# One multiplication for each quad of edges, over 128 folded nodes, with masked additions into two blocks

## The chip, the cores and the metric

The kernel runs on one core of a Trainium2 chip. The metric is the device time of one execution in microseconds (us). A core has five engines that run side by side, each with its own order of instructions: TensorE (PE, matrix multiplication), VectorE (DVE), ScalarE (ACT), GpSimd (POOL, which here issues the gathers and scatters) and SyncE (SP, which issues the plain transfers). They meet only at semaphores.

## What is computed

A layer of a graph network and a layer of routed experts, over 6250 nodes of 256 features and 100000 edges that are sorted by destination:

```python
xn = layernorm(x)
summed = segment_sum(xn[src], dst, n)            # one row for each node
deg = segment_sum(ones, dst, n)
agg = summed / maximum(deg, 1)
out = concatenate([xn, agg]) @ weight            # 512 x 256
x = x + out / norm(out) + bias
h = layernorm(x)                                 # then a router picks one of 8 experts
y = relu(h @ w1[e] + b1[e]) @ w2[e] + b2[e]      # with a capacity for each expert
x = x + y * gate
```

The change touches only the first two lines of sums, `segment_sum`.

## The kernel before

**Blocks, quads, visits.** The nodes lie in 49 blocks of 128, the accumulator `acc` holds 257 columns for each block (256 sums and the degree). The edges are cut into 196 quads of 512 (4 x 128). For a quad, GpSimd gathers 4 times 128 rows of the normalised `xn_d` into four slots of `ring`, which has eight slots, so two quads are in flight. VectorE builds a selection `sel` of 4 x 128 x 128 zeros and ones (L1130: column m is one where the edge's destination is node m of the block), TensorE multiplies it with the four gathered tiles into `ps_q` (L831), and VectorE adds `ps_q` to the block's columns of `acc` (L1139). One such round is a *visit*. Since edges are sorted, a quad has destinations in one block or in two; a quad that lies across the boundary of two blocks is visited twice, each visit with a selection, a multiplication and an addition of its own. The first and last block of each quad stand in a table, `qtab`, from which TensorE (`load_quad`) and VectorE (end of `turn`) load them into registers; the number of visits is kept in registers too, and the waits count by it.

**Trips.** 49 trips of four quads each make the main loop (8, 1 and 40 of them in three loops). Each trip t also carries one node block through the layer: transposes, the linear layer, norm, routing. From trip 9 on half of an expert's chunk goes along with each trip (`up_half`, `down_half`). On TensorE the pieces of this work are laid by hand between the matmuls of the quads (`plan`). VectorE's order in a trip is `turn` 0, routing, `turn` 1, result of a chunk, `turn` 2, new row and its slot, `turn` 3, next node; `turn(t, k)` waits for a finished visit, selects for the next and adds the finished one. `turn(t, 0)` also waits for ScalarE to have read the block that it prepares.

**GpSimd.** Its order in a trip is sixteen gathers (L499), then the dispatch of a node block's rows (L513). A gather waits for its slot to be free (`ring_free`, raised by the last visit's matmul on that slot) and, for every second quad, for its indices.

**Before the loop.** The rows of x come in by seven groups. VectorE takes statistics (`stats`), ScalarE makes the reciprocal roots and normalises six blocks of each group, VectorE the seventh, SyncE stores each group to `xn_d`, and the first gather waits for the last store (`xn_out`). In between, `edge_lists` (L1004 to L1013) reduces the destinations to the quads' first and last blocks, TensorE transposes the lists, ScalarE copies them to `dst_t` and `src_t`, and `quad_table` (L1018) makes `qtab`.

**After the loop.** Three more node blocks and the chunks that are left, with no gathers of edges; it is untouched by the change, apart from the last addition.

The core of the loop on VectorE, before:

```python
dve.wait_ge(visit_done, dve.snap(n) + 2)
select(..., (k + 1) % 2, ...)
add((k + 1) % 2, dve.snap(pending, ...))
dve.load(ends_of[k % 2], qtab[0:1, ds(t * QS + k + 2, 1), :])
```

## Time and profile before

| what | value |
| --- | --- |
| median of 3 runs | 1327.61 us (1324.6 to 1328.43) |
| the profiled execution's own time | 1327.24 us |
| its span, first to last instruction | 1325.1 us |
| mean granted TensorE clock | 0.901 of full speed |
| TensorE busy | 1040.3 us, 79% |
| GpSimd busy | 880.9 us, 66% |
| VectorE busy | 667.0 us, 50% |
| ScalarE busy | 469.4 us, 35% |

The profile is of one execution. Busy time counts instructions that do work; loads of registers, branches and semaphore operations are not counted, and neither is the time in which the issue of a DMA is made ready ahead of the instruction's own span. A gather on GpSimd is counted for the time in which it is issued, not until its rows land. Each group of instructions also has the idle time of its engine just before them, and what ended most of it ("issue" where no event explains it). Matmuls in float32 show as two records each. The span has three parts: up to about 62 us the prologue, to about 1160 us the loop, and then the tail.

### The profile page before, as it was taken

What the parts mean: (1) busy time and instruction counts of PE and PEld (TensorE: products, weight loads), DVE (VectorE), ACT (ScalarE), POOL (GpSimd) and SP (SyncE); (2) the same over time, 40 slices, a digit from 0 to 9 for tenths busy, and PEclk for the clock granted to TensorE, in tenths of its full rate; (3) what the DMA queues carried; (4) which work ended last, traced back from release to release, by engine and by line L of the source; (5) the groups of instructions that cost most, each with busy time, mean ns of one, the idle gap of its engine ahead of it and who ended that gap; (6) DMA issues with size and microseconds to landing.
All of it is one profiled execution on the core that took longest, in us unless ns stands there. A gap on an engine that the chain in (4) does not pass through costs nothing.

```text
span 1325.1 us, 25304 instructions
## 1 busy us (share of the span) xinstructions
PE 1040.3 (79%) x4275; PEld 760.1 (57%) x4276; DVE 667.0 (50%) x2809; ACT 469.4 (35%) x1500; POOL 880.9 (66%) x928
## 2 busy tenths in 40 slices
PE   1077677788989898888888988898888888867785
PEld 1055565566666665666566656666666565644553
DVE  8634334454555455545554555455545554544442
ACT  2522222233333334333433343333334432445442
POOL 3176767777777777777777777777777777754200
PEclk9988867788988899989998899988989998988998
DMA  7687787644444444444343444344344443443111
GB/s 243 207 254 242 220 245 230 199 122 122 133 123 120 127 131 121 120 119 130 115 120 115 125 117 119 114 128 118 111 123 122 118 119 116 118 112 99 48 41 36
DMA packets 107270, 180.26 MB, mean 136 GB/s; under 512 B 19979, under 2 KB 77504, under 8 KB 107248
## 3 DMA queue, kind: packets, MB, share of 16 engines
q0 software_dynamic: 43184, 112.04, 29.3%
q1 hardware_dynamic: 64064, 68.01, 17.0%
q14 instruction: 18, 0.15, 0.0%
q8 instruction: 4, 0.07, 0.0%
HBM read 149.47 MB, written 35.60 MB: 140 GB/s over the span
## 4 chain that ended last, share of the span: by engine, by line
PE 43%; DVE 14%; issue 13%; DMA 10%; DVEq 10%; ACT 7%; ACTq 1%; POOL 1%; SPq 0%; POOLq 0%
PE ps_q L831 25%; PE ps_a L886 7%; DMA ring<-xn_d,idx 6%; PE ps_y L915 4%; DVEq L1177 3%; PE ps_a L873 3%; DMA b_b<-in_L_ffn_b 2%; DVEq L1202 2%; PE ps_b L929 2%; DVE acc L1139 2%; DMA out<-ys 2%; DVEq L1181 1%; ACT xl L727 1%; PE ps_h L898 1%; ACT hid_t L719 1%
## 5 line engine op out<-in xcount | busy, mean ns | idle before, releaser
L499 POOL DMA_INDIRECT ring<-xn_d,idx x784 | 773.0, 986 | 307.2 <-issue 172.8
L831 PE MATMUL ps_q<-ring,sel 128*128 128x257 f32 x1952 | 605.3, 438 | 112.4 <-issue 45.7
L831 PEld LDWEIGHTS ps_q<-ring,sel 128*128 128x128 f32 x1952 | 384.0, 215 | 236.2 <-issue 98.1
L1130 DVE SCALAR_TENSOR_TENSOR sel<-lane,block,dst_t 128x512 f32<-128x512 bf16 x245 | 184.3, 752 | 446.7 <-PE ps_q L837 159.0
L886 PE MATMUL ps_a<-gw_sb,cat_t 128*128 128x256 f32 x416 | 129.5, 442 | 9.3 <-ACT cat_t L660 9.3
L727 ACT ACTIVATE xl<-row 128x256 f32<-128x256 f32 x52 | 31.2, 600 | 280.3 <-DVE row L1276 280.3
L915 PE MATMUL ps_y<-w_sb,hid_t 128*128 x496 | 120.3, 388 | 6.6 <-ACT hid_t L719 6.6
L898 PE MATMUL ps_h<-w_sb,hid_t 128*128 x204 | 102.1, 624 | 6.3 <-ACT hid_t L665 6.3
L886 PEld LDWEIGHTS ps_a<-gw_sb,cat_t 128*128 128x128 f32 x416 | 87.5, 223 | 31.4 <-ACT cat_t L660 10.1
L915 PEld LDWEIGHTS ps_y<-w_sb,hid_t 128*128 128x128 f32 x496 | 90.1, 190 | 23.8 <-issue 9.2
L1139 DVE TENSOR_TENSOR acc<-acc,ps_q 128x257 f32 x245 | 101.9, 416 | 3.0 <-PE ps_q L837 3.0
L513 POOL DMA_INDIRECT disp_d<-sent,slot x53 | 54.9, 1036 | 47.2 <-DVEq L1202 32.0
L740 ACT ACTIVATE cat_t<-ps_a 128x512 f32<-128x512 f32 x49 | 29.3, 597 | 156.0 <-PE ps_a L873 156.0
L719 ACT ACTIVATE hid_t<-ps_t,b_t 128x128 f32<-128x128 f32 x248 | 69.0, 371 | 27.4 <-PE ps_t L906 27.4
L923 PE MATMUL ps_a<-ident,xl 128*128 128x128 f32 x104 | 23.0, 303 | 60.8 <-ACT xl L727 60.8
L698 ACT ACTIVATE xl<-ps_a 128x256 f32<-128x256 f32 x52 | 19.9, 383 | 120.8 <-PE ps_a L886 120.8
L521 POOL DMA_INDIRECT out<-ys x12 | 11.8, 986 | 73.2 <-DVEq L1202 72.0
L898 PEld LDWEIGHTS ps_h<-w_sb,hid_t 128*128 128x128 f32 x204 | 35.3, 193 | 38.9 <-issue 34.1
L923 PEld LDWEIGHTS ps_a<-ident,xl 128*128 128x128 f32 x104 | 10.7, 144 | 75.4 <-ACT xl L727 75.2
L929 PEld LDWEIGHTS ps_b<-gatew_sb,cat_t 128*128 128x128 f32 x212 | 36.9, 229 | 24.2 <-ACT cat_t L732 19.7
L713 ACT ACTIVATE hid<-ps_h 128x512 f32<-128x512 f32 x51 | 30.4, 596 | 54.6 <-PE ps_h L898 54.6
L873 PE MATMUL ps_a<-ident,cat 128*128 128x128 f32 x208 | 47.5, 373 | 0.0
(200 smaller groups left out, 1184.1 us busy)
## 6 DMA issues: line engine op xcount, KB each, us to landing
w_sb<-in_L_ffn_w SPq DMA_DIRECT2D x32, 512.0 KB
ring<-xn_d,idx POOLq DMA_INDIRECT x784
disp_d<-hid SPq DMA_DIRECT2D x8, 1040.0 KB, 7.3
xb<-in_x SPq DMA_DIRECT2D x51, 128.0 KB
out<-row SPq DMA_DIRECT2D x51, 128.0 KB
xn_d<-w_sb SPq DMA_DIRECT2D x6, 896.0 KB
w_sb<-in_x SPq DMA_DIRECT2D x5, 896.0 KB, 11.9
ys<-disp_d SPq DMA_DIRECT2D x32, 130.0 KB, 2.1
```

The lines of the kernel that those rows point to most:

```text
L499: pool.indirect_dma_start(ring[:, (k % 2) * TQ + j, 0:D], None, xn_d[:, :], bass.IndirectOffsetOnAxis(ap=idx[:, k * TQ + j:k * TQ + j + 1] ...
L513: pool.indirect_dma_start(disp_d[:, :], bass.IndirectOffsetOnAxis(ap=slot[0:rows, 0:1], axis=0), sent[0:rows, :], None, bounds_check=EX * ...
L719: done = act.activation(hid_t[:, j, :], ps_t[:, j, :], ACT.Relu, bias=b1_t[:, ds(e * JF + j, 1)])
L727: act.activation(xl[:, :], row[:, 0:D], ACT.Identity, scale=row[:, C_RSTD:C_RSTD + 1], bias=row[:, C_OFF:C_OFF + 1]).then_inc(xl_ready, 1)
L831: mm = pe.matmul(ps[:, 0:AW], sel[:, s, j, :], ring[:, (k % 2) * TQ + j, 0:AW], start=(j == 0), stop=(j == TQ - 1), skip_group_check=True)
L873: last_ = pe.transpose(ps_a[:, k, :], cat[:, k * P:(k + 1) * P], ident[:, :])
L886: last_ = pe.matmul(ps_a[:, 0:KD, :], cat_t[:, k, :], gw_sb[:, k, :], start=(k == 0), stop=(k == 2 * KD - 1))
L898: last_ = pe.matmul(to[:, :], xc_t[:, k, :], w1_sb[:, k, ds(expert() * F + h * 512, 512)], start=(k == 0), stop=(k == KD - 1))
L915: last_ = pe.matmul(ps_y[:, 0:D], hid_t[:, j, :], w2_sb[:, j, ds(expert() * D, D)], start=(j == 0), stop=(j == JF - 1))
L929: last_ = pe.matmul(ps_b[:, D + 2 * EX:D + 3 * EX], cat_t[:, k, :], gatew_sb[:, k, :], start=(k == 0), stop=(k == KD - 1))
L1130: dve.scalar_tensor_tensor(out=sel[:, s, :, :], in0=lane[:, :].rearrange("p (j m) -> p j m", j=1).to_broadcast((P, TQ, P)), scalar=block0[ ...
L1139: dve.tensor_tensor(to, to, ps_q[s][:, 0:AW], ALU.add).then_inc(acc_done, 1)
```

## The change

Each quad now has one window of 128 nodes of its own. It begins at the quad's first node, rounded down to a multiple of 32, and its nodes are folded onto the 128 columns: node n has column n mod 128, whichever of the two blocks it lies in. So a quad is multiplied once. When the sums are added, a mask over the partitions splits them: the columns from the first group of 32 on belong to the first block, those below it to the next. The second, masked addition runs only for a quad that reaches into the next block. Only should a quad reach beyond its window, further windows are made in a separate pass before the loop (`extra_windows`, on four engines), guarded by a number that the prologue computes.

What moves with it: the edge lists' preparation gains operations on VectorE (`edge_lists`, `quad_windows`) and on GpSimd (the folding of the destinations); the sources are transposed before the destinations; `quad_table` is made after group 3 instead of after group 0; TensorE no longer loads a quad's ends and no longer waits for additions (`acc_done`), since a visit is counted by the trip and the quad alone; in `turn` the addition comes before the selection.

```diff
@@ GpSimd, before the gathers
+            pool.wait_ge(qbase, 1)
+            for h in range(2):
+                low = dst_i.bitcast(FP32)[0:QH, h * QE:(h + 1) * QE]
+                full = dst_f[0:QH, h * QE:(h + 1) * QE]
+                pool.tensor_scalar(low, dst_i[0:QH, h * QE:(h + 1) * QE], qlo[0:QH, h:h + 1], float(-P),
+                                   ALU.is_lt, ALU.mult)
+                pool.tensor_scalar(full, full, qfirst[0:QH, h:h + 1], None, ALU.subtract).then_inc(pool_step, 1)
+                pool.wait_ge(pool_step, 3 + h)
+                pool.tensor_tensor(full, full, low, ALU.add).then_inc(dst_folded, 1)
             pool.wait_ge(xn_out, 16 * (NG + 2))
...
+                pool.wait_ge(qtab_ready, 1)
+                pool.sem_inc(pool_turn, 1)
+                pool.load([v_end], ends[0:1, 2:3])
+                pool.reg_mov(v, 1)
+                with pool.While(lambda: pool.snap(v) < pool.snap(v_end)):
...
@@ TensorE
-            def quad(t, k, between):
-                pe.reg_mov(b, ends_of[0])
-                with pe.While(lambda: pe.snap(b) < pe.snap(ends_of[1])):
-                    pe.wait_ge(sel_ready, pe.snap(n) + 2)
-                    pe.wait_ge(acc_done, pe.snap(n) + 2)
-                    visit(t, k, (k + 1) % 2, False)
...
+            def quad(t, k, between):
+                ps = ps_q[k % 2]
+                pe.wait_ge(sel_ready, t * QS + k + 1)
                 for j in range(TQ):
                     pe.wait_ge(gathered[(k % 2) * TQ + j], 16 * (2 * t + k // 2 + 1))
...
@@ VectorE, edge_lists and quad_windows
+                dve.tensor_scalar(dst_i[0:QH, :], dst_i[0:QH, :], P - 1, None, ALU.bitwise_and)
+                dve.drain()
+                dve.tensor_scalar(qgi[0:QH, :], qmi[0:QH, :], 7, None, ALU.logical_shift_right)
+                dve.tensor_scalar(qsi[0:QH, :], qmi[0:QH, 0:2], P - GN, None, ALU.bitwise_and)
+                dve.drain()
+                dve.tensor_scalar(qfirst[0:QH, :], qgi[0:QH, 0:2], float(P), None, ALU.mult)
+                dve.tensor_copy(qlo[0:QH, :], qsi[0:QH, :])
+                dve.drain().then_inc(qbase, 1)
...
@@ VectorE, the loop
+            def add_part(sums, part, b, first):
+
                 to = acc[:, ds(b * AW, AW)]
-                dve.tensor_tensor(to, to, ps_q[s][:, 0:AW], ALU.add).then_inc(acc_done, 1)
...
+                dve.scalar_tensor_tensor(out=to, in0=sums[:, 0:AW], scalar=mask[:, part, ds(first, 1)], in1=to,
+                                         op0=ALU.mult, op1=ALU.add)
...
+            def add(s):
+                first, group = pending[s]
+                b = dve.snap(first, min_val=0, max_val=NB - 1)
+                add_part(ps_q[s], 0, b, dve.snap(group, min_val=0, max_val=GB - 1))
+                with dve.While(lambda: dve.snap(group) > 0):
+                    add_part(ps_q[s], 1, dve.snap(dve.snap(first) + 1, min_val=0, max_val=NB - 1),
+                             dve.snap(group, min_val=0, max_val=GB - 1))
+                    dve.reg_mov(group, 0)
...
+                dve.wait_ge(visit_done, t * QS + k + 1)
+                add(s)
+                selection(dve.snap(t * QS + k + 1, min_val=0, max_val=NQ), s, 0).then_inc(sel_ready, 1)
+                dve.load(pending[s], qtab[0:1, ds(t * QS + k + 1, 1), :])
```

## Rows read from the trace of the kernel before

**Rows 1.** The page, busy us of each engine, share of the span, instructions.
```profile
PE 1040.3 (79%) x4275; PEld 760.1 (57%) x4276; DVE 667.0 (50%) x2809; ACT 469.4 (35%) x1500; POOL 880.9 (66%) x928
```

**Rows 2.** The page, the chain that ended last, by engine.
```profile
PE 43%; DVE 14%; issue 13%; DMA 10%; DVEq 10%; ACT 7%; ACTq 1%; POOL 1%; SPq 0%; POOLq 0%
```

**Rows 3.** Groups: count, busy us, mean ns of one, idle before, its releasers.
```profile
L499 POOL DMA_INDIRECT ring<-xn_d,idx x784 | 773.0, 986 | 307.2 <-issue 172.8
L831 PE MATMUL ps_q<-ring,sel 128*128 128x257 f32 x1952 | 605.3, 438 | 112.4 <-issue 45.7
...
L1130 DVE SCALAR_TENSOR_TENSOR sel<-lane,block,dst_t 128x512 f32<-128x512 bf16 x245 | 184.3, 752 | 446.7 <-PE ps_q L837 159.0
...
L1139 DVE TENSOR_TENSOR acc<-acc,ps_q 128x257 f32 x245 | 101.9, 416 | 3.0 <-PE ps_q L837 3.0
```

**Rows 4.** GpSimd in order of time: start, length, [idle before, releaser].
```profile
281.48 0.95 POOL L499 DMA_INDIRECT ring<-xn_d,idx  x1 [0.30 <-issue]
282.73 0.95 POOL L499 DMA_INDIRECT ring<-xn_d,idx  x1 [0.30 <-PE ps_q L831]
```

**Rows 5.** GpSimd in order of time: loop's start, some dispatches, loop's end.
```profile
61.57 1.07 POOL L499 DMA_INDIRECT ring<-xn_d,idx  x1 [46.20 <-DMA xn_d<-w_sb]
...
88.53 1.04 POOL L513 DMA_INDIRECT disp_d<-sent,slot  x1 [0.30 <-issue]
...
256.28 1.09 POOL L513 DMA_INDIRECT disp_d<-sent,slot  x1 [0.30 <-issue]
...
278.87 1.02 POOL L513 DMA_INDIRECT disp_d<-sent,slot  x1 [0.31 <-PE ps_q L831]
...
1142.34 1.02 POOL L513 DMA_INDIRECT disp_d<-sent,slot  x1 [0.30 <-issue]
...
1158.52 0.95 POOL L499 DMA_INDIRECT ring<-xn_d,idx  x1 [0.30 <-issue]
1164.46 3.86 POOL L529 DMA_DIRECT2D ring<-res_d  x7 [3.67 <-PE ps_q L831]
```

**Rows 6.** The gathers' group from 63 to 280 us, then from 280 to 1140.
```profile
L499 POOL DMA_INDIRECT ring<-xn_d,idx x147 | 143.9, 979 | 61.2 <-issue 30.3 <-PE ps_q L831 28.8 <-ACT idx L628 1.5
...
L499 POOL DMA_INDIRECT ring<-xn_d,idx x623 | 615.3, 988 | 195.1 <-issue 139.8 <-PE ps_q L831 45.0 <-ACT idx L628 10.4
```

**Rows 7.** GpSimd's waits for TensorE, 63 to 280, 280 to 1140: total, times, longest.
```profile
POOL ring L499 <- PE ps_q L831: 28.8, 45, 2.4
...
POOL ring L499 <- PE ps_q L831: 45.0, 138, 0.9
```

**Rows 8.** TensorE in order of time, three stretches of the ring's matmuls.
```profile
166.58 1.22 PE L831 MATMUL ps_q<-ring,sel 128*128 128x257 f32 x2 [1.55 <-issue]
...
527.70 1.92 PE L831 MATMUL ps_q<-ring,sel 128*128 128x257 f32 x4
...
535.69 1.90 PE L831 MATMUL ps_q<-ring,sel 128*128 128x257 f32 x8
```

**Rows 9.** Windows: us; PE, PEld, DVE, ACT, POOL busy; clock, DMA share, GB/s.
```profile
63.00:280.00 217.00, 158.01 (x574) 118.62 (x574) 89.68 (x360) 52.19 (x180) 153.28 (x156) 0.81 0.73 223
280.00:1140.00 860.00, 743.68 (x3151) 549.40 (x3152) 452.29 (x1883) 313.99 (x1036) 653.38 (x661) 0.91 0.42 121
```

**Rows 10.** Prologue in order of time, VectorE, and GpSimd's cast.
```profile
19.75 1.20 DVE L1005 TENSOR_REDUCE w_sb<-w_sb 98x2 f32<-98x1024 f32 x1
...
30.48 0.58 DVE L1018 CAST qtab<-ps_b 1x392 int16<-1x392 f32 x1 [0.43 <-issue]
...
35.78 0.17 DVE L1089 SCALAR_TENSOR_TENSOR w_sb<-w_sb 128x14 f32<-128x14 f32 x1 [1.49 <-ACT w_sb L599]
...
10.78 1.04 POOL L483 CAST w_sb<-w_sb 98x1024 f32<-98x1024 int32 x1 [1.87 <-DMA w_sb<-in_src]
```

**Rows 11.** ScalarE in order of time, its first reciprocal roots.
```profile
24.98 0.31 ACT L597 ACTIVATE w_sb<-w_sb,eps_t 128x14 f32<-128x14 f32 x1 [22.91 <-DVE w_sb L1081]
```

**Rows 12.** Waits of the whole span: VectorE before L1190, total, times, longest.
```profile
DVE sm L1190 <- issue: 32.3, 51, 0.9
```

**Rows 13.** Windows, columns as in rows 9.
```profile
523.00:527.00 4.00, 2.12 (x10) 1.37 (x11) 1.08 (x4) 2.88 (x9) 3.08 (x4) 1.00 0.32 93
527.00:531.00 4.00, 4.00 (x15) 3.10 (x14) 2.99 (x18) 1.18 (x4) 3.09 (x4) 0.57 0.38 112
```

More of the change, by code:

```diff
@@ L27 @@
 PAD_DST = 16383
+GN = 32
+GB = P // GN
 XG = 7
@@ L471, in _ @@
             pool.memset(xb[:, :], 0.0)
+            pool.memset(mask[:, 0, :], 1.0)
+            pool.memset(mask[:, 1, :], 0.0).then_inc(pool_step, 1)
+            pool.wait_ge(pool_step, 2)
+            for g in range(1, GB):
+                pool.memset(mask[0:g * GN, 0, g:g + 1], 0.0)
+                pool.memset(mask[0:g * GN, 1, g:g + 1], 1.0)
             pool.iota(lane[:, :], [[1, P]], base=0, channel_multiplier=0, allow_small_or_imprecise_dtypes=True)
@@ L629, in gather_rows, with extra_windows @@
                                src_t[:, ds(t * QS + half * 2, 2), :], ACT.Copy).then_inc(idx_ready, 1)
+            def extra_windows():
+                v, v_end = (act.alloc_register(m) for m in ("window", "window_end"))
+                act.wait_ge(qtab_ready, 1)
+                act.load([v_end], ends[0:1, 2:3])
+                act.reg_mov(v, 1)
+                with act.While(lambda: act.snap(v) < act.snap(v_end)):
+                    with act.Fori(0, NQ) as q:
+                        act.wait_ge(extra_added, q + 1)
+                        act.activation(idx[:, 0:TQ].rearrange("p (q j) -> p q j", j=TQ), src_t[:, ds(q, 1), :], ACT.Copy
+                                       ).then_inc(extra_idx, 1)
+                    act.wait_ge(extra_added, NQ + 1)
+                    act.reg_mov(v, v_end)
+            extra_windows()
             gather_rows(0, 0)
@@ L823, in _, with extra_windows @@
             pe.wait_ge(qtab_ready, 2)
-            def visit(t, k, s, final, between=()):
-                ps = ps_q[s]
+            def extra_windows():
+                v, v_end, i = (pe.alloc_register(m) for m in ("window", "window_end", "extra"))
+                pe.load([v_end], ends[0:1, 2:3])
+                pe.reg_mov(v, 1)
+                pe.reg_mov(i, 1)
+                with pe.While(lambda: pe.snap(v) < pe.snap(v_end)):
+                    with pe.Fori(0, NQ) as q:
+                        pe.reg_mov(v, 1)
+                        with pe.While(lambda: pe.snap(v) < pe.snap(v_end)):
+                            pe.wait_ge(extra_sel, pe.snap(i))
+                            pe.wait_ge(extra_in, 16 * TQ * (q + 1))
+                            for j in range(TQ):
+                                mm = pe.matmul(ps_q[0][:, 0:AW], sel[:, 0, j, :], ring[:, j, 0:AW],
+                                               start=(j == 0), stop=(j == TQ - 1))
+                            mm.then_inc(extra_visit, 1)
+                            pe.reg_add(i, i, 1)
+                            pe.reg_add(v, v, 1)
@@ L945, in steps @@
                     return run
-                plan = [[steps((prev, gate), (up_half, load_expert), (quads, load_quad, 1)),
+                plan = [[steps((prev, gate), (up_half, load_expert)),
                          steps((node, cat_transposes)),
@@ L954, in trip @@
                          steps((up_half, up, 0), (down_half, down, (0, 1, 2, 3)))],
-                        [steps((quads, load_quad, 3)),
+                        [steps(),
                          steps(),
```

190 lines of the change are left out of this document (110 added, 80 removed).

## The prediction, made before the changed kernel was run

> **What bounds the kernel now.** I read the busy times first. TensorE leads with 1040.3 us, GpSimd has 880.9 us, VectorE 667.0 us [rows 1], and the chain that ended last names TensorE for 43% and GpSimd for 1% [rows 2]. Read so far, TensorE paces the kernel, and the 49 multiplications that the change takes out (245 selections against 196 quads [rows 3]) would all come off the end. So the next view is GpSimd's own order of work, since it issues every gather of the loop. There each gather is issued for 0.94 to 0.95 us, then come 0.30 us, then the next: one every 1.25 us [rows 4]. The reader should see that the 0.30 us stand there whatever is named as the releaser; it is the least gap, not a wait. The busy share hides it: 784 gaps of 0.30 us are 235 us that count as idle. With its own minimum counted, GpSimd is full.
>
> How full is worked out for the stretch of the loop. The first gather starts at 61.57, the last ends at 1158.52 + 0.95 = 1159.47, which is 1097.9 us [rows 5]. Idle time ahead of all gathers is 307.2 us [rows 3]; of it 46.2 us lie before the first one [rows 5] and 783 x 0.30 = 234.9 us are the least gap. That leaves 26 us in which GpSimd truly waited for a free slot of the ring; the gap is printed rounded, so some 3 us of these are rounding, and I count 23. By stretch: from 63 to 280 it is 61.2 - 147 x 0.30 = 17 us, from 280 to 1140 it is 195.1 - 623 x 0.30 = 8 us [rows 6]. The waits of GpSimd agree: 28.8 us in 45 waits for TensorE in the first stretch, a mean of 0.64; 45.0 us in 138 in the second, a mean of 0.33, next to nothing above the 0.30 [rows 7]. So from trip 9 on TensorE and GpSimd go at the same pace, with GpSimd at its floor. The floor of a trip is 16 gathers x (0.986 + 0.30) plus a dispatch of 1.04 + 0.30 = 21.9 us, and the trips between the dispatches at 278.87 and 1142.34 take 863.5 / 39 = 22.1 us [rows 3, 5].
>
> **The change part by part.**
>
> *Fewer multiplications.* 49 visits of 8 TensorE passes (4 float32 matmuls, each recorded twice) go. Eight passes in a row took 1.90 us at the full clock [rows 8]; over all visits it is 605.3 / 245 = 2.47 us [rows 3]. TensorE sheds about 49 x 2.47 = 121 us, 2.5 us a trip. VectorE sheds 49 selections of 0.752 us. What is late next is the gather issue. Only the 23 us of true waiting can come off the loop. How much of them does? In trips 1 to 7 a trip takes (256.28 - 88.53) / 7 = 24.0 us [rows 5], 2.1 above the floor, and the visit taken out is worth 2.5; but in this stretch the DMA engines are 73% busy and the clock stands at 0.81 [rows 9], so I leave 2.5 us there, and 0.5 later. Gain: 23 - 3 = 20 us.
>
> *The per-quad bookkeeping.* TensorE no longer loads the quad's ends, nor waits for the earlier addition. In the first stretch a gap of 1.55 us that no releaser explains stands where that load is (166.58, behind the gate's matmuls) [rows 8]. I price its removal at nothing, as GpSimd's floor covers it; it helps TensorE get to that floor. GpSimd's gather code in the loop is unchanged.
>
> *Masked additions.* Before there were 245 additions of 0.416 us; now there are 196, and one more for each quad that straddles two blocks, 48 or 49 with 49 blocks, so again some 245. They become three-operand operations with a mask. The nearest rows are the addition, 0.416, and the selection of 512 columns in the same form, 0.752 [rows 3]. The addition is 257 wide and reads PSUM, so I take 0.42 to 0.50. The addition now stands ahead of the next selection, so TensorE gets its selection some 0.5 us after the earlier visit ends (1 us for a straddling quad), but that is the selection of the quad after the one being multiplied, a whole quad ahead. Cover: TensorE's work on the quad between, about 5 us. If that cover were gone the cost would be 196 x 0.5 = 98 us, but every quad would have to wait. Price: nothing.
>
> *The prologue.* VectorE's edge lists gain a bitwise operation over 98x1024 integers ahead of the second group's statistics. Nearest rows: a reduction of that size, 1.20 us, and GpSimd's cast of it, 1.04 us [rows 10]. With two more tiny steps I take +1.3 us (bounds 0.8 and 2). This is on the path: ScalarE stood waiting 22.91 us for just those statistics [rows 11] and worked nearly without pause until the last group, whose store releases the first gather. The window arithmetic (some ten tiny operations, about 1.7 us) sits where VectorE waits 1.49 us for ScalarE [rows 10], so it is nearly covered; the table (0.58 us [rows 10]) moves to a later group with slack. The order of the lists' transposes is turned so that the sources go first; GpSimd's six folding operations, of half the cast's size, take 3 to 6 us and have some 5 us before ScalarE wants the second copy. If this is short, ScalarE stands still for up to 3 us: the upper bound of the prologue is 5 us.
>
> *The guard for further windows.* Each engine loads a number from memory, compares it and jumps over a loop that should run no time. On GpSimd this stands after the wait for the stored rows and before the first gather, so it is exposed. The trace has no such load on GpSimd; the nearest is VectorE's load before its operation of L1190, 32.3 us in 51 waits, 0.63 us [rows 12]. With the jump I take 0.9 us; the bounds are 0.4 and 3 us.
>
> *Behind the loop.* After 1159.47 nothing changes but the last masked additions. TensorE ends its last quad on the landing of the last gathers, and GpSimd waits 3.67 us for it [rows 5]: landing time, which stays. Price: nothing.
>
> *The length of a gather.* The mean is 0.986 where the shortest is 0.95: 28 us in all. What lengthens them is not settled by these rows; I leave it as it is, with 5 us either way.
>
> Sum: the profiled execution took 1327.24 us. 1327.2 - 20 + 1.3 + 0.9 = 1309.4 us. The median is 0.4 us above the profiled time, so the forecast is 1310 us.
>
> **The rivals.**
>
> *The clock of TensorE falls and TensorE becomes the pace (ends slower).* From 280 to 1140 TensorE is busy 743.7 us at a clock of 0.91 [rows 9]: over 38.8 trips this is 19.2 us a trip, or 17.4 us at the full clock, with 3.0 us idle. Taking out 1.9 leaves 15.5 at the full clock. Half of the idle time stood ahead of the ring's matmuls, much of it for the extra visits, so some 1.7 us stay. A trip of TensorE's own is then 15.5 / clock + 1.7. It meets the floor of 21.9 at a clock of 0.77; at 0.70 it is 23.8 us, 1.7 above today, and 39 such trips make 66 us, so, with 12 us still won in the first trips and 2 lost in the prologue, 1327 - 12 + 2 + 66 = 1383 us. At 0.75 it is 22.4, about 10 us lost in the loop, which roughly cancels the gain of the first trips. For it: TensorE idles 1.9 of 4 us from 523 to 527, and in the next 4 us the granted clock is 0.57, most of it at the lower of its two levels (1.2 against 2.4 GHz), where four passes take 1.92 us instead of about one [rows 8, 13]; the change adds idle time. Against it: the first stretch, with more idle time still (158.0 us busy in 217 at 0.81), kept 0.81 [rows 9]. The Trainium skill, "TensorE: Matmul & The Clock Gate", Part 1, says the same as a rule: the throttled state is the default and activity releases it, which speaks against a change that leaves TensorE less busy. By that rule the clock drops, by these rows not below 0.77. Chance 8%.
>
> *TensorE alone sets the pace.* Then all of 49 x 2.47 = 121 us come off: 1206 us. For it: rows 1 and 2. Against it: it needs gathers faster than one in 1.25 us. Chance 2%.
>
> *The early waits are transfers.* While weights and fillers stream, the DMA engines are 73% busy [rows 9]; if late landings are what holds TensorE there, the 17 us of the first stretch stay, and 23 - 17 - 2 = 4 us come off: 1326 us, within the noise. Chance 9%.
>
> *The change doesn't do what it says.* If the guard let a further window run, 196 more gathers of four would come first, 784 x 1.25 = 980 us: 2300 us. A quad has 512 of 100000 edges over 6250 nodes, about 32 nodes, and a window holds 128 minus an alignment below 32. Chance 1%.
>
> **How the numbers follow.** Forecast 80%, clock 8%, transfers 9%, TensorE alone 2%, further window 1%. The range around 1310: down by the 3 us left as waiting and 5 us of gather length, to 1302; up by the prologue's 3, the guard's 2, the gathers' 5, and into the transfers' case, to 1323. It leaves out the clock's case, half of the transfers' and the two small ones, and a little of the forecast's own. A difference of 0.3% (4 us) is about what a measurement of this kernel can tell. Faster: 0.80 + 0.02 + a third of the transfers' case = 0.85; same: 0.07; slower: 0.08.
>
> **What would show it.** In the profile of after: gathers again one in 1.25 us, idle ahead of them down from 307 to about 285 us; first gather at 63 to 65; the loop 1078 us long; TensorE about 100 us less busy and idle before the ring's matmuls, with GpSimd's gathers as the releaser; trips of 21.9 us. Wrong would be: GpSimd's waits on TensorE as long as before or longer (clock or transfers), a clock below 0.77, a first gather after 67, or gathers whose own length has moved by more than 5 us in the sum.

## The result, and the profile after

The changed kernel takes 1297.91 us (median of 8 runs, 1295.16 to 1299.96) against 1327.28 us before on the same chips: a ratio of 0.9777 with a 95% interval of 0.9761 to 0.9793, or 29.4 us less. The forecast was 1310 with a range from 1302 to 1323. The direction was right, and so was GpSimd's issue of gathers as the pace; the time lies 4 us below the lower end. Of the runs further down, one execution fell into a slower state, the profiled one of e7 (1486.66 us at a mean granted clock of 0.576), so its trace serves for one count alone.

The page of the kernel after, profiled in an execution of 1300.26 us (span 1298.4, mean granted clock 0.95): busy times and the chain by engine, then groups (line, engine, operation, out<-in, count | busy, mean ns | idle before, releaser). They answer to [rows 1 to 3].

```profile
PE 949.3 (73%) x3895; PEld 628.9 (48%) x3896; DVE 664.8 (51%) x2774; ACT 480.8 (37%) x1500; POOL 875.7 (67%) x942
...
DMA 47%; PE 23%; issue 13%; DVE 6%; POOL 3%; ACT 3%; DVEq 3%; POOLq 1%; ACTq 0%; SPq 0%
DMA ring<-xn_d,idx 42%; PE ps_q L915 15%; PE ps_h L963 3%; DMA b_b<-in_L_ffn_b 2%; POOL ring L550 2%; DMA out<-ys 2%; PE ps_a L951 2%; PE ps_b L994 1%; PE ps_a L938 1%; DVEq L1309 1%; ACT w_sb L673 1%; DVE acc L1195 1%; DVEq L1284 1%; ACT xl L793 0%; DVE w_sb L1164 0%
...
L550 POOL DMA_INDIRECT ring<-xn_d,idx x784 | 757.8, 967 | 279.1 <-issue 152.6
L915 PE MATMUL ps_q<-ring,sel 128*128 128x257 f32 x1568 | 532.8, 436 | 225.9 <-DMA ring<-xn_d,idx 216.1
...
L1228 DVE SCALAR_TENSOR_TENSOR acc<-ps_q,mask,acc 128x257 f32 x245 | 118.8, 485 | 392.0 <-PE ps_q L919 291.8
L1218 DVE SCALAR_TENSOR_TENSOR sel<-lane,block,dst_t 128x512 f32<-128x512 bf16 x197 | 147.2, 747 | 11.3 <-issue 11.2
```

TensorE is 91 us less busy (1040.3 to 949.3), and the chain has moved from TensorE to the landings of the ring's gathers (42%). TensorE's ring matmuls now wait 216 us for those landings; before it was 18.8 us. GpSimd still issues 784 gathers, and a gather is issued for 0.967 us in the mean, where it took 0.986 before.

The order of GpSimd's own work, first and last gather (start, us):

```profile
68.66 1.10 POOL L550 DMA_INDIRECT ring<-xn_d,idx  x1 [36.00 <-issue]
70.07 0.97 POOL L550 DMA_INDIRECT ring<-xn_d,idx  x1 [0.30 <-issue]
...
1131.09 0.95 POOL L550 DMA_INDIRECT ring<-xn_d,idx  x1 [0.30 <-issue]
1132.35 0.95 POOL L550 DMA_INDIRECT ring<-xn_d,idx  x1 [0.30 <-issue]
```

The cadence of one in 1.25 us is the same, the loop starts later and ends earlier. With [rows 5], and with each gather taken as the gap ahead of it plus its own length, the two spans (1325.1 and 1298.4) come apart into four terms. "Waits" is idle time over the least gap of 0.30 us, "length" is what the 784 gathers take beyond 0.947 us each, the usual shortest of both traces:

| term, us | before | after | difference | forecast |
|---|---|---|---|---|
| up to the first gather | 61.57 | 68.66 | +7.1 | +2.2 |
| waits of GpSimd in the loop | 23.0 | 4.9 | -18.1 | -20 |
| length of the gathers | 31.4 | 16.4 | -15.0 | 0 |
| from the last gather's end to the span's end | 165.6 | 165.1 | -0.5 | 0 |
| whole loop, first gather to last | 1097.9 | 1064.6 | -33.3 | -20 |

(The last line holds the two of waits and length and, the same in both, the 784 gathers and the dispatches at their shortest. The first, the fourth and the last line sum to -26.7, the difference of the spans.)

So the largest term was forecast well, the prologue with the guard cost three times as much as said, and a term that the forecast had left alone brought 15 us. Two of the signs of being wrong that the prediction named have come up: the first gather starts after 67, and the gathers' own length has moved by more than 5 us. The experiments are about the last: what lengthens a gather?

### The profile page after: what moved, and what is told of

The parts are those of the page before. It is cut to its first block, busy times and chain, and to the rows that moved or that the text cites. A ratio compares the mean times of both kernels' runs of the same rounds, so it can differ in the third digit from the quotient of the medians.

```text
span 1298.4 us, 22771 instructions
## 1 busy us (share of the span) xinstructions
PE 949.3 (73%) x3895; PEld 628.9 (48%) x3896; DVE 664.8 (51%) x2774; ACT 480.8 (37%) x1500; POOL 875.7 (67%) x942
## 4 chain that ended last, share of the span: by engine, by line
DMA 47%; PE 23%; issue 13%; DVE 6%; POOL 3%; ACT 3%; DVEq 3%; POOLq 1%; ACTq 0%; SPq 0%
DMA ring<-xn_d,idx 42%; PE ps_q L915 15%; PE ps_h L963 3%; DMA b_b<-in_L_ffn_b 2%; POOL ring L550 2%; DMA out<-ys 2%; PE ps_a L951 2%; PE ps_b L994 1%; PE ps_a L938 1%; DVEq L1309 1%; ACT w_sb L673 1%; DVE acc L1195 1%; DVEq L1284 1%; ACT xl L793 0%; DVE w_sb L1164 0%
## 5 line engine op out<-in xcount | busy, mean ns | idle before, releaser
L550 POOL DMA_INDIRECT ring<-xn_d,idx x784 | 757.8, 967 | 279.1 <-issue 152.6
L915 PE MATMUL ps_q<-ring,sel 128*128 128x257 f32 x1568 | 532.8, 436 | 225.9 <-DMA ring<-xn_d,idx 216.1
L915 PEld LDWEIGHTS ps_q<-ring,sel 128*128 128x128 f32 x1568 | 269.8, 202 | 407.9 <-DMA ring<-xn_d,idx 315.6
L1228 DVE SCALAR_TENSOR_TENSOR acc<-ps_q,mask,acc 128x257 f32 x245 | 118.8, 485 | 392.0 <-PE ps_q L919 291.8
L1218 DVE SCALAR_TENSOR_TENSOR sel<-lane,block,dst_t 128x512 f32<-128x512 bf16 x197 | 147.2, 747 | 11.3 <-issue 11.2
L951 PE MATMUL ps_a<-gw_sb,cat_t 128*128 128x256 f32 x416 | 119.1, 413 | 7.6 <-ACT cat_t L726 7.6
L951 PEld LDWEIGHTS ps_a<-gw_sb,cat_t 128*128 128x128 f32 x416 | 80.2, 203 | 24.9 <-ACT cat_t L726 8.5
L648 ACT ACTIVATE sm<-sm,eps_t 128x1 f32<-128x1 f32 x52 | 15.3, 294 | 96.2 <-DVE sm L1363 96.2
L971 PE MATMUL ps_t<-ident,hid 128*128 128x128 f32 x248 | 37.8, 275 | 5.7 <-ACT hid L779 5.7
L679 ACT ACTIVATE idx<-src_t 128x8 int32 (+1 forms) x99 | 20.6, 208 | 57.5 <-PE ps_q L915 57.5
```

What stands on the lines that cost most here:

```text
L550: pool.indirect_dma_start(ring[:, (k % 2) * TQ + j, 0:D], None, xn_d[:, :], bass.IndirectOffsetOnAxis(ap=idx[:, k * TQ + j:k * TQ + j + 1] ...
L915: mm = pe.matmul(ps[:, 0:AW], sel[:, k % 2, j, :], ring[:, (k % 2) * TQ + j, 0:AW], start=(j == 0), stop=(j == TQ - 1), skip_group_check=True)
L951: last_ = pe.matmul(ps_a[:, 0:KD, :], cat_t[:, k, :], gw_sb[:, k, :], start=(k == 0), stop=(k == 2 * KD - 1))
L971: last_ = pe.transpose(ps_t[:, j, :], hid[:, j * P:(j + 1) * P], ident[:, :])
L1218: return dve.scalar_tensor_tensor(out=sel[:, s, :, :], in0=lane[:, :].rearrange("p (j m) -> p j m", j=1).to_broadcast((P, TQ, P)), scalar= ...
L1228: dve.scalar_tensor_tensor(out=to, in0=sums[:, 0:AW], scalar=mask[:, part, ds(first, 1)], in1=to, op0=ALU.mult, op1=ALU.add)
```

## The experiments

In each, the first number is the median with its range, then the ratio to the kernel before on the same chip. Each run's trace was read by the same four terms. Unless said otherwise the diff is against the changed kernel.

**Is GpSimd's cadence the pace?** (e1) The last of the 16 gathers of each trip is left out.

```diff
+                if k == QS - 1 and j == TQ - 1:
+                    return
 ...
```

> The kernel of after, with one gather of the sixteen of each trip left out (the last tile of the fourth quad is multiplied with the rows that its slot held before, so the sums are not the reference's). Theory (GpSimd's cadence of one gather in 1.25 us paces the loop): 49 gathers fewer are 49 x 1.25 = 61 us, so about 1237 us, trips near 20.4 us instead of 21.6. Rival (TensorE, or transfers, pace the loop): TensorE's work is the same and the time stays within 5 us of 1298.

Measured: 1232.57 us (1232.02 to 1235.73), ratio 0.9289 (0.925 to 0.9327). 49 gathers fewer took 65.3 us off: 1.33 us each. The loop is 1001.1 us long, its waits 9.8. That is the gather's own 1.25 and a little more, and TensorE did the same number of multiplications. The run takes a sixteenth of the transfers out too, so by itself it doesn't part the issue of a gather from its transfer; that GpSimd had only 4.9 us of waits in the whole loop of the changed kernel does. GpSimd's issue order is the pace, as said.

**Is TensorE a second pace close behind?** (e2) Two extra matmuls for each quad put back more of TensorE's time than the change had removed.

```diff
+                for _ in range(2):
+                    pe.matmul(ps[:, 260:512], sel[:, k % 2, j, :], gw_sb[:, 0, 0:252],
+                              start=True, stop=True, skip_group_check=True)
```

> The kernel of after, with two more float32 matmuls (252 columns, into an unused part of the bank) at the end of every quad: about 0.86 us of TensorE in a quad, 3.4 us in a trip, 168 us in all. Theory (GpSimd paces): TensorE has some 4 us of slack in a trip, all of it is swallowed, within 6 us of 1298, and the gathers' rows stay one in 1.25 us. Rival (TensorE paces): up to 168 us longer, about 1465.

Measured: 1328.71 us (1323.54 to 1331.01), ratio 1.0007 (0.9983 to 1.003), so 31 us slower than the change. The groups:

```profile
L550 POOL DMA_INDIRECT ring<-xn_d,idx x784 | 773.8, 987 | 288.6 <-issue 188.9 <-PE ps_q L915 94.1 <-ACT idx L679 4.9
...
L920 PE MATMUL ps_q<-gw_sb,sel 128*128 128x252 f32 x784 | 207.5, 389 | 0.0
```

Both theories missed. TensorE got 207.5 us of work and the end moved by 31. The loop is 26.5 us longer. Of these 9.6 are GpSimd's waits; 15.9 are gathers that became longer, 0.987 in the mean, as before the change. More work on TensorE alone changed how long GpSimd issues one gather. Something that moves with TensorE's timing must stand between; the counts further down show what.

**The prologue.** In e3 the source lists' copies stay ahead of the statistics' groups and the target lists' copies go behind the second group, so that ScalarE doesn't wait for GpSimd's folding.

```diff
-            for m, to in enumerate((src_t, dst_t)):
+            def copy_lists(m, to):
 ...
+            copy_lists(0, src_t)
             for g in range(NG):
+                if g == 2:
+                    copy_lists(1, dst_t)
+                    act.wait_ge(edges_t, 5)
+                    act.activation(b1_t[:, :], ps_a[:, 0, 0:EX * JF], ACT.Copy).then_inc(edges_copied, 1)
```

> The kernel of after, with ScalarE's copies of the folded destinations and of b1 moved behind its first two groups of normalisation. Theory (ScalarE's 3.89 + 0.47 us of waiting for GpSimd's folding is what held the stores of the normalised rows): the first gather starts 4 to 5 us sooner (about 64.2 instead of 68.7), and the whole is 4 to 5 us shorter, 1293.5. Rival (the stores or the loads of x set the first gather): first gather within 1 us, time the same.

Measured: 1293.75 us (1291.65 to 1295.77), ratio 0.9745 (0.9715 to 0.9776). The first gather starts at 65.00, 3.7 us earlier, and nothing else in the loop moved (1063.2 us). The hole that it takes away, in the kernel after, GpSimd's and ScalarE's order of work:

```profile
22.80 2.02 POOL L517 TENSOR_SCALAR w_sb<-w_sb 98x512 f32<-98x512 int32 x1 [7.11 <-DVEq L1081]
24.81 1.57 POOL L519 TENSOR_SCALAR w_sb<-w_sb 98x512 f32<-98x512 f32 x1
26.46 1.27 POOL L521 TENSOR_TENSOR w_sb<-w_sb 98x512 f32<-98x512 f32 x1
...
31.40 1.26 POOL L521 TENSOR_TENSOR w_sb<-w_sb 98x512 f32<-98x512 f32 x1
```

```profile
28.80 1.04 ACT L665 ACTIVATE dst_t<-ps_a 128x392 int16<-128x392 f32 x1 [0.47 <-PE ps_a L865]
33.73 1.04 ACT L665 ACTIVATE dst_t<-ps_t 128x392 int16<-128x392 f32 x1 [3.89 <-PE ps_t L865]
```

Folding runs from 22.80 to 32.66, 9.9 us for six operations, where 3 to 6 were forecast, and ScalarE waits 3.89 us ahead of the last copy.

**The guard.** (e4) The four calls that would run a further window are removed from the engines.

```diff
-            extra_windows()
```

> The kernel of after, without the guarded pass for further windows on all four engines (it never runs with these edges). Theory: what is left of the prologue's growth is the guard ahead of the first gather: first gather 1.0 to 1.6 us sooner (67.1 to 67.7), whole 1 to 2 us shorter. Rival (the guard is hidden and the stores land later): within 0.4 us.

Measured: 1295.82 us (1291.97 to 1297.74), ratio 0.975 (0.9709 to 0.979); the first gather at 67.32, 1.3 us earlier. The guard costs 1.3 us where 0.9 was forecast. The time's own difference, 2 us, is within its range. Both repairs together (e8: e3's, and GpSimd's wait for the stored rows moved behind the guard, so that the guard runs while it would wait anyway):

> The kernel of after with both repairs of the prologue: ScalarE's late copies behind its second group, and GpSimd's guard evaluated before the wait for the stored rows. Theory (the two parts add up): first gather 3.7 + 1.3 us sooner than in after, at 63.5 to 64.2, and the whole 4.5 to 6 us shorter than after on the same chip. Rival (one hides the other): no more than 4 us.

Measured: 1292.52 us (1291.34 to 1296.6), ratio 0.9741 (0.9714 to 0.9769).

```profile
63.63 1.11 POOL L551 DMA_INDIRECT ring<-xn_d,idx  x1 [30.94 <-DVE ends L1151]
```

The two add up: 68.7 to 63.6. No run parts the 2.1 us that are left over the 61.57 before. By the rows of the kernel after they lie on VectorE ahead of the normalisation: its new bitwise operation takes 0.69 us, and two tiny operations with two inputs take 1.22 and 0.58 us while GpSimd folds, where both took 0.17 before.

```profile
21.34 0.69 DVE L1074 TENSOR_SCALAR w_sb<-w_sb 98x1024 int32<-98x1024 int32 x1
...
26.54 1.22 DVE L1175 SCALAR_TENSOR_TENSOR w_sb<-w_sb 128x14 f32<-128x14 f32 x1 [0.73 <-ACT w_sb L650]
27.84 0.58 DVE L1177 TENSOR_TENSOR w_sb<-w_sb 128x14 f32<-128x14 f32 x1
```

**Is it where the selection stands among the additions?** (e5) The addition stands ahead of the selection since the change. Here the selection goes first again, and the signal comes from a `drain`, which gives it once VectorE's operations ahead of it have ended.

```diff
+                selection(dve.snap(t * QS + k + 1, min_val=0, max_val=NQ), s, 0)
                 add(s)
-                selection(dve.snap(t * QS + k + 1, min_val=0, max_val=NQ), s, 0).then_inc(sel_ready, 1)
+                dve.drain().then_inc(sel_ready, 1)
```

> The kernel of after, with the selection ahead of the masked additions again, as before the change (the signal for TensorE comes after both). It moves each selection about 0.5 us earlier against the gathers. Theory (a gather that starts while a VectorE operation with two inputs in SBUF runs is held until that ends; the gathers' shortest length is 0.95): the selections now fall on gather starts, the gathers' sum of length over 0.95 goes from 15 us to between 30 and 60 us, time up by 14 to 45 us (1312 to 1343), and the gathers' busy time in the profile shows it. Rival (the gathers got shorter because there are 49 fewer selections or because the addition has another form): sum and time within 4 us of after.

Measured: 1303.42 us (1301.24 to 1305.2), ratio 0.9829 (0.9786 to 0.9873): below the 1312 to 1343 of the theory, and 5.5 us above the changed kernel, where the rival allowed 4. The lengthening did not come back (12.5 us against 16.4), as the rival has it; waits did (13.6 against 4.9). TensorE's signal now comes after both operations and a drain, and VectorE's order is late: the chain names it for 39% (its queue included) and DMA for 10%. Putting the selection first did not make gathers longer; the run also moves the signal, so it doesn't try the order alone.

**Which operation of VectorE holds a gather?** Laid over each other, the traces show a pattern. Where the held gather stands, in the kernel before, VectorE and then GpSimd:

```profile
1143.44 0.75 DVE L1130 SCALAR_TENSOR_TENSOR sel<-lane,block,dst_t 128x512 f32<-128x512 bf16 x1 [2.85 <-ACT cat L647]
```

```profile
1143.66 1.38 POOL L499 DMA_INDIRECT ring<-xn_d,idx  x1 [0.31 <-ACT idx L628]
1145.35 0.95 POOL L499 DMA_INDIRECT ring<-xn_d,idx  x1 [0.30 <-issue]
```

The gather starts 0.22 us into a selection that has 0.53 us to go, and takes 1.38 instead of 0.95. A count over the 784 gathers of each trace: those that start while an operation of VectorE runs that has at least 0.13 us to go, what these operations had to go in the sum, and what those gathers took beyond 0.947 us in the sum. (What was expected of the later runs quotes sums of a less complete count, such as 38 us for e11 where the full one has 39.7.)

```
            under a selection         under an addition        all gathers
            n   to go  lengthened     n    to go  lengthened    lengthened
before      92   37.9    21.4         65    18.2     0.1          31.4
after       24   11.7     8.0        109    40.6     0.2          16.4
e2         129   77.0    26.4         30     9.6     0.1          32.3
e5          37   13.4     5.7        122    48.6     0.2          12.5
```

Gathers that start under an addition, masked or not, are as short as any. Those that start under a selection are held, and by how much goes with where in the selection they start (kernel before, means):

```
gather starts so far into the selection, us   0-0.1  0.1-0.2  0.2-0.3  0.3-0.4  0.4-0.5  0.5-0.6
gathers                                         10      21       12       9        6        28
selection has to go, us                        0.72    0.60     0.49     0.39     0.30     0.21
gather lengthened, us                          0.11    0.47     0.37     0.26     0.17     0.09
```

From 0.1 us on the gather is longer by what the selection has to go, less 0.13. Those that start in its first 0.1 us mostly get by (in e2 there are 62 of them, lengthened by 0.04 in the mean). The selection is built from `lane` and `dst_t`, both in SBUF; one operand of the addition lies in PSUM. What is left of the last column stands for the most part under VectorE's other operations with both inputs in SBUF: COPY_PREDICATED and TENSOR_TENSOR of 128x256 on `cat`, `row` and `ys` have 8.3 us of it in the kernel before and 6.4 after. So the theory became: an operation with two inputs in SBUF holds a gather, one with fewer does not; and how often it happens depends on the phase between the two engines, that is, on where in the one's operation the other's begins. Two experiments put the same operation of 252 columns into the place between the selection and its signal, once with both inputs in SBUF (e6), once with one of them in PSUM (e7).

```diff
-                selection(dve.snap(t * QS + k + 1, min_val=0, max_val=NQ), s, 0).then_inc(sel_ready, 1)
+                selection(dve.snap(t * QS + k + 1, min_val=0, max_val=NQ), s, 0)
+                dve.scalar_tensor_tensor(out=ps_q[s][:, 260:512], in0=gw_sb[:, 0, 0:252], scalar=1.0,
+                                         in1=gb_sb[:, 0:252], op0=ALU.mult, op1=ALU.add)  # e7: in1=ps_q[s][:, 0:252]
+                dve.drain().then_inc(sel_ready, 1)
```

> The kernel of after, with one more VectorE operation of 252 columns behind each selection, both inputs in SBUF, some 0.43 us. Theory of the two inputs: it lies across gather starts, gathers are held, sum of length over 0.95 up by 15 to 35 us, time up by as much. Rival (VectorE's load as such, or nothing): the same as the run with one input.

> As the run before, but the second input comes from PSUM: same columns, about the same length. Theory of the two inputs: no gather is held by it, the gathers' lengths and the time stay within 4 us of after. Rival (any busy VectorE lengthens gathers): as much longer as with two inputs.

Measured: e6 1382.69 us (1381.47 to 1383.18), ratio 1.043 (1.0386 to 1.0474); e7 1387.34 us (1384.58 to 1486.66), ratio 1.0457 (1.0411 to 1.0502). The groups of e6 and of e7:

```profile
L1284 DVE SCALAR_TENSOR_TENSOR ps_q<-gw_sb,gb_sb 128x252 f32<-128x252 f32 x196 | 82.9, 423 | 0.0
```

```profile
L1284 DVE SCALAR_TENSOR_TENSOR ps_q<-gw_sb,ps_q 128x252 f32<-128x252 f32 x196 | 82.0, 419 | 0.0
```

In time both missed: 85 and 89 us over the changed kernel, alike. e6's loop is 81 us longer: 44 are waits ahead of gathers (49.1 against 4.9), 17 waits ahead of dispatches, 12 the gathers' own length and 8 the dispatches'. With 0.42 us and a drain more between an addition and the signal to TensorE, VectorE's order sets the pace (the chain names it for 51%, its queue included), and a small term cannot be read in the total. The granted clock fell as well, to 0.83 from 280 to 1100 us against 0.99; what that costs is not parted from it. The overlap count parts them: 39 gathers started under e6's operation, with 9.9 us to go, and were lengthened by 4.4; 27 started under e7's, with 8.2 to go, and were lengthened by 0.0.

**Is it the phase?** e9 is the changed kernel once more; e11 has the same operations with only a drain between selection and signal (its edit stands below); e10 leaves out the second addition for quads that straddle two blocks.

```diff
-                selection(dve.snap(t * QS + k + 1, min_val=0, max_val=NQ), s, 0).then_inc(sel_ready, 1)
+                selection(dve.snap(t * QS + k + 1, min_val=0, max_val=NQ), s, 0)
+                dve.drain().then_inc(sel_ready, 1)
```

> The changed kernel itself, on the same chip as its variants, as their measure: 0.976 to 0.979 of the kernel before, its loop 1064 to 1066 us, its gathers 15 to 17 us over their shortest length.

> The kernel of after without the second, masked addition (the sums of a quad's nodes in the next block are lost, so the result is not the reference's). Theory as predicted (the additions are covered, GpSimd paces): within 3 us of after. Rival (VectorE's own order is a second pace, as the runs with more work on it suggest): 49 additions and loops fewer, 0.5 us each and more, 10 to 25 us shorter.

> The kernel of after with the signal for TensorE given by a drain behind the selection instead of by the selection: nothing but a tenth or two of a microsecond later. It parts what the runs with an extra operation cost: if the late signal alone did it, some 20 us and more over after; if VectorE's order is near its limit but not over, 0 to 8 us.

Measured: e9 1297.93 (1296.97 to 1300.67), ratio 0.9785 (0.9759 to 0.9811); e10 1293.47 (1292.33 to 1296.42), ratio 0.9753 (0.9719 to 0.9787); e11 1330.14 (1326.29 to 1332.83), ratio 1.0023 (1.0001 to 1.0045). Groups of e9, then of e11, then e11's order of work, VectorE and GpSimd:

```profile
L550 POOL DMA_INDIRECT ring<-xn_d,idx x784 | 758.3, 967 | 277.7 <-issue 151.0 <-PE ps_q L915 125.2 <-ACT idx L679 1.3
```

```profile
L550 POOL DMA_INDIRECT ring<-xn_d,idx x784 | 790.8, 1009 | 278.0 <-issue 189.0 <-PE ps_q L915 76.4 <-ACT idx L679 7.0
```

```profile
709.97 0.75 DVE L1218 SCALAR_TENSOR_TENSOR sel<-lane,block,dst_t 128x512 f32<-128x512 bf16 x1
```

```profile
710.30 1.23 POOL L550 DMA_INDIRECT ring<-xn_d,idx  x1 [0.30 <-issue]
711.84 0.96 POOL L550 DMA_INDIRECT ring<-xn_d,idx  x1 [0.30 <-issue]
```

e9 came out as expected. The drain of e11 made the kernel 32 us slower, with the waits unchanged (278.0 against 277.7 us idle): all of it is in the gathers' length, 758.3 to 790.8. 152 gathers started under a selection, where in e9 it was 22, and they were lengthened by 39.7 us. Nothing was added to VectorE's work but a moment. Whether the drain moves the selections directly or by TensorE, whose granted clock from 280 to 1100 us is 0.95 here and 1.00 in e9, is open. e10's 4.5 us lie between its two expectations and are likewise in the length (10.4 against 15.7 us), not in the waits: 1.3 of them under selections, 3.2 under the other operations with two inputs.

**Does one input in PSUM end it?** The selection reads `lane` from a copy in an unused part of the accumulation tile. The shape, the count, the order and the length of a selection stay (751 ns against 752 in the kernel before); the copy is float32 where `lane` is bf16. That the type is not what ends the hold can be seen in e6, whose operation has two float32 inputs in SBUF and held gathers.

```diff
-                    out=sel[:, s, :, :], in0=lane[:, :].rearrange("p (j m) -> p j m", j=1).to_broadcast((P, TQ, P)),
+                    out=sel[:, s, :, :], in0=ps_q[s][:, 260:388].rearrange("p (j m) -> p j m", j=1).to_broadcast((P, TQ, P)),
 ...
+            for ps in ps_q:
+                dve.tensor_copy(ps[:, 260:388], lane[:, :])
```

e12 has it on the version with both repairs (e8), e13 on e11, e14 on the kernel before.

> The kernel with both repairs of the prologue, and besides with the column numbers of the selections read from a free part of the PSUM bank instead of SBUF, so that a selection has one input in SBUF. Theory (only VectorE operations with two inputs in SBUF hold a gather): the 7 to 8 us by which selections lengthened gathers go, the gathers' sum over 0.95 is 8 to 9 us instead of 16, and the whole is 5 to 8 us shorter than e8, 1285 to 1288 us. Rival (any VectorE operation holds them, or the phase alone decides): within 2 us of e8.

> The run with the late signal (e11, 32 us slower than after, its gathers 48 us over their shortest length), now with the column numbers in PSUM. Theory of the two inputs: nothing is held any more by selections, the 38 us of lengthening under selections go, the time is back at 1290 to 1300 us. Rival (the drain slows TensorE or VectorE, and the longer gathers only go along with it): stays near 1330.

> The kernel of before, with nothing changed but the column numbers of the selections in PSUM. Theory: the 21 us by which selections lengthened its gathers go, its gathers' sum over 0.95 falls from 31 to about 10 us, time 1303 to 1312 (part of it may be given back as waits for TensorE, which was close behind). Rival (TensorE is the pace of before): no change, and the waits of GpSimd for TensorE grow by what the gathers lose.

The groups of the gathers in e12, e13 and e14:

```profile
L551 POOL DMA_INDIRECT ring<-xn_d,idx x784 | 750.6, 957 | 274.1 <-PE ps_q L920 127.7 <-issue 111.9 <-DMA xn_d<-w_sb 31.0
```

```profile
L550 POOL DMA_INDIRECT ring<-xn_d,idx x784 | 748.2, 954 | 305.2 <-issue 211.8 <-PE ps_q L915 85.4 <-ACT idx L679 6.7
```

```profile
L499 POOL DMA_INDIRECT ring<-xn_d,idx x784 | 748.1, 954 | 317.9 <-issue 182.0 <-PE ps_q L831 76.3 <-DMA xn_d<-w_sb 46.5
```

| run | us (range) | ratio (interval) | under a selection: n, to go, lengthened | waits | length |
|---|---|---|---|---|---|
| e12 | 1283.92 (1278.29 to 1285.64) | 0.9676 (0.9646 to 0.9706) | 28, 10.6, 0.0 | 4.9 | 9.2 |
| e13 | 1313.47 (1312.02 to 1315.37) | 0.9908 (0.9877 to 0.9938) | 96, 40.9, 0.0 | 31.3 | 6.7 |
| e14 | 1305.73 (1297.82 to 1311.94) | 0.9835 (0.9801 to 0.9869) | 87, 35.8, 0.0 | 33.6 | 6.3 |

In e14 nearly as many gathers start under a selection as before (87 against 92, with 35.8 us to go against 37.9), and they are lengthened by nothing, where it was 21.4 us. The one difference is where, and in which type, the selection reads one of its inputs. With e6 and e7 that settles the cause of the longer gathers. Of the 25.1 us of length 10.6 came back as waits, so the loop is 14.6 us shorter; the median is 20.5 us below that of the kernel before. e13 takes the length from 48.5 to 6.7 us but gives 27 back as waits, so it came out slower than expected. The chain names VectorE for 41% there, its queue included, which points to the signal behind the drain; but the granted clock from 280 to 1100 us is 0.83 too, where e11 had 0.95, and the two are not parted. In e12 the 7.2 us under selections that e8 has are gone; it is 8.6 us below e8, where 5 to 8 were expected, and the fastest version, 14 us ahead of the change.

## Why the prediction was right and wrong

**What bounds the kernel**: right. GpSimd's gathers, one in 1.25 us, set the pace, and the share of busy time and the chain both pointed elsewhere. e1 shows it for the changed kernel, and of 91 us less of TensorE's work nothing came off the end but 18 us of GpSimd's waits. In the kernel before TensorE was as close behind as the prediction had it: of 25.1 us taken from the gathers in e14, 10.6 came back as waits.

**Fewer multiplications**, -20: right within 2 us (-18.1). GpSimd's waits went from 23.0 to 4.9. No run parts the multiplications from the bookkeeping that went with them. TensorE itself shed less than the 121 us that were said: 72.5 in the ring's matmuls, 91 in all. A quad's eight passes kept it busy for 2.72 us (532.8 / 196) where a visit had taken 2.47, now that they wait for landings in between.

**The length of a gather**, unchanged within 5 us: this is the step that failed. It measured -15, three times its bound, and alone it carries the time out of the range. The forecast had read 0.986 against 0.95 and called the 28 us not settled, and then gave them no link to the change. There is one. Its first half, that selections hold gathers, is shown by e14; its second, why they now hold fewer, is read from the rows. Before, TensorE and GpSimd went at the same pace and selections fell anywhere: of the 237 that began within 1.4 us behind a gather's start, 127 ended by the time the next could start. 92 gathers started under one. After, TensorE waits for each quad's gathers to land. VectorE follows a while behind, and of 178 such selections 145 end by then (in e11, whose gathers are the longest, 24 of 192). Its order of work and GpSimd's at such a place:

```profile
710.77 0.49 DVE L1228 SCALAR_TENSOR_TENSOR acc<-ps_q,mask,acc 128x257 f32 x1 [1.39 <-PE ps_q L919]
711.17 0.75 DVE L1218 SCALAR_TENSOR_TENSOR sel<-lane,block,dst_t 128x512 f32<-128x512 bf16 x1
```

```profile
710.59 0.95 POOL L550 DMA_INDIRECT ring<-xn_d,idx  x1 [0.30 <-PE ps_q L915]
711.84 0.95 POOL L550 DMA_INDIRECT ring<-xn_d,idx  x1 [0.30 <-issue]
```

The selection begins 0.58 us behind the first gather's start and ends at 711.92, 0.08 us into the next gather, which is not lengthened. 24 gathers are hit instead of 92, 8.0 us instead of 21.4. That 49 selections fewer are built is the smaller part: a fifth of 21.4, an estimate of some 4 us. e11 shows how much hangs on the phase: the same selections, one drain more, 39.7 us.

**Masked additions**, nothing: right as to cover, with a rider. They take 0.485 us (0.42 to 0.50 was said). The second one for a straddling quad costs 4.5 us (e10), again by the gathers' length. VectorE's order is a close second pace: a drain and 0.42 us more ahead of the signal cost 85 us (e6), most of it as waits. The drain alone cost 32 (e11), all of it as the gathers' length, so the one is not a part of the other.

**The prologue**, +1.3 and at most +5: it measured 5.8 (7.1 less the guard), mis-sized and just over its bound. VectorE's part was well sized: ScalarE's first roots start at 25.92, 0.94 us later than before. Folding took 9.9 us, not 3 to 6, which left ScalarE standing for 3.9 (e3: 3.7 us come back). GpSimd's first pass over 98x512 from integers takes 2.02 us, twice the 1.04 that its cast of the double size took; halving the cast's time by size was the wrong row for two-step arithmetic. The bound for that hole had been 3 us.

**The guard**, +0.9: 1.3 (e4). **Behind the loop**, nothing: right, the end differs by 0.5 us. **Per-quad bookkeeping**, nothing: not shown by itself; if it brought anything, that is within the 18.1 us.

The misses partly cancel, which is luck: without the two that came out higher, the time would lie some 7 us further below the range. Measured against the sum, prologue and guard came out 4.9 us higher and the waits 1.9, the lengths 15.0 lower and the end 0.5: 8.7 us lower together, and the profiled execution took 1300.3 us where the sum had said 1309.4. The median lies 2.3 us below the profiled execution and so 12 us below the forecast.

**The rivals.** The clock did not fall, it rose. The windows of 280 to 1100, before and then after (us; busy and count of TensorE, its loads, VectorE, ScalarE, GpSimd; clock; DMA share; GB/s):

```profile
280.00:1100.00 820.00, 707.54 (x3001) 522.85 (x3002) 430.39 (x1792) 299.47 (x989) 622.83 (x630) 0.91 0.42 121
```

```profile
280.00:1100.00 820.00, 650.14 (x2782) 428.50 (x2780) 438.12 (x1807) 315.89 (x1012) 622.91 (x648) 0.99 0.43 125
```

TensorE is busy 57 us less in these 820 us, and its granted clock goes from 0.91 to 0.99 of its upper level, 2.4 GHz. The Trainium skill, "TensorE: Matmul & The Clock Gate", Part 1, states that the throttled state is the default and activity releases it. The prediction took this to mean that less work in the sum lowers the clock; this trace does not agree with that reading, nor do others. In the same window e2 has more work than the kernel before and the full clock, and e13 has the changed kernel's matmuls at 0.83:

```profile
280.00:1100.00 820.00, 726.14 (x3304) 526.75 (x3302) 427.79 (x1756) 307.44 (x989) 628.10 (x631) 1.00 0.43 122
```

```profile
280.00:1100.00 820.00, 660.54 (x2689) 498.99 (x2688) 426.65 (x1755) 303.67 (x977) 603.38 (x629) 0.83 0.43 122
```

What differs along with the clock is where TensorE stands idle. The waits for landings ahead of the ring's matmuls are new, 165.2 us in 329 waits in this window, a mean of 0.5, and go with the higher clock. The waits for ScalarE ahead of the transposes of `xl` go with a lower one; in the same window, for the kernel before and for e13 (us in total, times, longest):

```profile
PE ps_a L923 <- ACT xl L727: 47.8, 36, 1.9
```

```profile
PE ps_a L988 <- ACT xl L793: 139.3, 37, 5.7
```

The changed kernel and e2 have none of these (0.99 and 1.00), e11 has 3.9 us (0.95), e14 49.9 (0.92), e5 110.1 (0.85) and e6 163.3 (0.83). Whether these waits are the reason was not tried: no run changes them alone. That the early waits are transfers is wrong too (the waits went). TensorE alone as the pace would have brought 1206 us.

## What to carry to other kernels

Count an engine's least gap between instructions as occupied before you say which engine is full, and read the length of its instructions against the shortest one: time beyond that has a cause, and the overlap with each other engine's operations can find it. An operation of VectorE with both inputs in SBUF delays a gather on GpSimd that starts under it; put one input in PSUM where GpSimd is the pace. A change of one engine's load can move the phase of the others, as e2 and e11 show, so a term that depends on overlap wants its own bounds.

## What the runs showed of the hardware

**VectorE's two-input operations hold GpSimd's gathers.** 92 gathers that started under a selection with both inputs in SBUF took 21.4 us longer in all; 87 that started under it with one input in PSUM took 0.0 longer (e14). Where the gather starts more than 0.1 us into the operation, the hold is what the operation still had to go, less about 0.13 us. So the engines meet not only at semaphores, as the opening says: VectorE delays GpSimd here with no semaphore between them. This is what the Trainium skill, "SBUF — State Buffer", section "Who interferes with whom", states as a rule: a VectorE instruction with two SBUF inputs contends with a GpSimd instruction that reads SBUF, and one with at most one, outside the modes that take both ports, does not. The traces agree, with 4.4 us against 0.0 for one operation in both forms (e6, e7).

**The other way round**, two of VectorE's tiny two-input operations of 14 columns took 1.22 and 0.58 us while GpSimd was folding, where both took 0.17 before. The first ends at 27.76, with GpSimd's operation of 26.46 to 27.73; no run takes the overlap away, so the cause is argued.

**A drain's moment is worth 32 us** (e11 against the changed kernel), though it keeps no engine busy and GpSimd's waits stay the same: the gathers' own length grew by as much, 15.7 to 48.5 us, most of it under selections.

**The granted clock rose with less work**: 0.91 to 0.99 for the change, and 1.00 in e2 with more work than either; 0.83 in e13, with no more matmuls than the change.
